# Block ends without a drain of GpSimd, and the last block's result loads issued by two engines

## The chip, the cores and the metric

The kernel runs on one core of one Trainium2 chip. The metric is the device time of one launch in microseconds. A core has five engines with instruction streams of their own: TensorE (PE in the profile, its weight loads PEld), VectorE (DVE), ScalarE (ACT), GpSimd (POOL) and SyncE (SP), which only issues transfers. They meet through semaphores.

## What is computed

Two transformer layers over x of shape (8, 512, 128), both with a mixture of eight experts as the feed-forward part:

```python
x = L0_attn_x                                   # (8, 512, 128)
x = x + _L0_attn_ref(_layernorm(x), ...)        # causal, 16 heads, latent keys and values
x = x + _L0_ffn_ref(_layernorm(x), ...)         # top-1 of 8 experts, capacity 768, gelu
x = x + _L1_attn_ref(_layernorm(x), ...)        # leaky relu, 16 heads, value size 64
x = x + _L1_ffn_ref(_layernorm(x), ...)         # top-2 of 8 experts, relu:
    mask = zeros_like(logits, bool).at[arange(n)[:, None], top_idx].set(True)
    gate = softmax(where(mask, logits, -inf))
    h = relu(einsum('td,edh->teh', xt, W1) + b1)
    y = einsum('teh,ehd->ted', h, W2) + b2
    out = einsum('ted,te->td', y, gate)
```

All of it is float32. For the top-2 layer every token has two expert results, each already multiplied by its gate, which are added to x at the very end.

## The kernel before

The program is written engine by engine. It is a row of nine blocks, and inside a block each engine has its own list of instructions with explicit semaphore waits; the order is the one written. In order of time the blocks are: attention of layer 0 (L187), the reciprocal root for the normalization (L1830), routing (L1333), experts (L1574), attention of layer 1 (L738), the root again (L1830), routing again (L1333), experts again (L1574), and the last block (L1751). x stays on chip throughout, as 32 tiles of 128 tokens by 128 features.

At the end of a block stands a barrier of all five engines. Before, it has this form: each of the four engines other than GpSimd executes a DRAIN that itself raises a "gather" semaphore, then waits for a "release" semaphore. GpSimd executes a DRAIN, waits for four arrivals, and raises the release. These instructions carry the line of their block.

In an expert block (`moe`), GpSimd first scatters the normalized tokens into per-expert slots in HBM (L1723: 32 tiles in layer 0, 2 times 32 in layer 1). SyncE loads weights and slots for each tile of 256 slots, TensorE, ScalarE and VectorE compute it, and GpSimd scatters the results of each tile to the rows of the buffer `results` in HBM with two indirect DMAs (L1733). After the last tile GpSimd waits until all of these have landed (L1739), and its block ends. Attention of layer 1 begins with loads of these rows, seven by ScalarE (L1104) and one by SyncE; GpSimd begins it with a memset (L847) and has its next work at L851.

The last block adds the two results of every token to x and stores x. ScalarE issues all 16 loads, two for each of the eight batches b; VectorE waits for both loads of a batch and adds one after the other (L1767); SyncE stores the batch (L1773) and waits for all eight stores in the end. One load or store is 128 partitions by 4 rows of 512 bytes, 256 KB. Transfers that ScalarE issues run on queue 10 of the profile, those of SyncE on queue 1.

Of the kernel before, what the change touches and what calls it, by code (L numbers as in the profile page):

```python
# [14 lines left out]
B = 8  # L15
TT = T // P
# [59 lines left out]
def attention0(nc, ctx, X, MV, RSTD, C, w, scratch, x_in):  # L76
# [49 lines left out]
    with buffers:  # L126
# [57 lines left out]
        ready = sem("ready")  # L184
        IDENTITY, STACKS = 7, 9

        with nc.Block() as block:  # L187

            @block.sync
            def _(sp):  # L190
# [411 lines left out]
def attention1(nc, ctx, X, MV, RSTD, C, w, scratch, ffn_out):  # L602
# [54 lines left out]
    with buffers:  # L657
# [77 lines left out]
        STACKED = 2 * 16 * sum(len(c) for c in COPIES)  # L735
        MROWS = 2 * 16

        with nc.Block() as block:  # L738

            @block.sync  # L740
            def _(sp):
# [514 lines left out]
def moe(nc, ctx, layer, X, MV, RSTD, C, w, xbuf, ybuf):  # L1256
# [8 lines left out]
    TOP = 1 if layer == 0 else 2  # L1265
# [9 lines left out]
    def sem(name):  # L1275
        return ctx.enter_context(nc.semaphore(L + name))

    U32, I32 = mybir.dt.uint32, mybir.dt.int32
    with buffers:
# [9 lines left out]
        with routing:  # L1289
# [24 lines left out]
            with (nc.psum_tensor(L + "xt_ps", [P, 2, T], F32) as XTP,  # L1314
# [15 lines left out]
                def sl(t, n):  # L1330
                    return bass.ds(t, n)

                with nc.Block() as block:  # L1333
                    @block.sync
                    def _(sp):
                        sp.dma_start(WR[:, :], w["router"]).then_inc(w_in, 16)
                        if layer == 1:
                            sp.dma_start(BR[:, :], w["br"].rearrange("(a e) -> a e", a=1)
                                         .broadcast_to([P, E])).then_inc(w_in, 16)
# [208 lines left out]
        with work:  # L1548
# [22 lines left out]
            biased = sem("biased")  # L1571
            NL = 4

            with nc.Block() as block:  # L1574
                @block.sync
                def _(sp):
                    def load(j, m, before):
# [167 lines left out]
        with nc.sbuf_tensor(L + "yg", [P, TOP, NT, D], F32) as YG:  # L1745

            rows_in = C["rows_in"]
            added = sem("added")
            stored = sem("stored")
            results = ybuf[0:TOP * B * T].rearrange("(k t p) d -> p k t d", k=TOP, p=P)  # L1750
            with nc.Block() as block:  # L1751
                @block.scalar
                def _(act):
                    for b in range(B):
                        tiles_of = slice(b * TT, (b + 1) * TT)
                        for k in range(TOP):
                            act.dma_start(YG[:, k, tiles_of, :], results[:, k, tiles_of, :]).then_inc(rows_in[b], 16)  # L1757

                @block.vector
                def _(dve):  # L1760
                    for b in range(B):
                        dve.wait_ge(rows_in[b], 16 * TOP)
                        for k in range(TOP):
                            if k:
                                dve.wait_ge(added, TOP * b + k)
                            of = slice(b * TT, (b + 1) * TT)
                            dve.tensor_tensor(X[:, of, :], X[:, of, :], YG[:, k, of, :], ALU.add).then_inc(added, 1)  # L1767

                @block.sync
                def _(sp):  # L1770
                    for b in range(B):
                        sp.wait_ge(added, TOP * (b + 1))
                        sp.dma_start(C["out"][:, b * TT:(b + 1) * TT, :],  # L1773
                                     X[:, b * TT:(b + 1) * TT, :]).then_inc(stored, 16)
                    sp.wait_ge(stored, 16 * B)
# [8 lines left out]
def fill_views(C):  # L1784
    views = []
    for buf, rows in ((C["xbuf"][0], E * CAP), (C["xbuf"][1], 2 * B * T + E * TS)):
        views += [buf[r:r + ZERO_ROWS].rearrange("(p c) d -> p c d", p=P) for r in range(0, rows, ZERO_ROWS)]
    views += [C["ybuf"][0][r:r + ZERO_ROWS].rearrange("(p c) d -> p c d", p=P) for r in range(0, B * T, ZERO_ROWS)]
    return views


def program(nc, a, out):
    with ExitStack() as ctx:
        def sb(name, shape, dt=F32):
            return ctx.enter_context(nc.sbuf_tensor(name, shape, dt))

        def sem(name):
            return ctx.enter_context(nc.semaphore(name))

        X = sb("x", [P, NT, D])  # L1800
        MV = sb("mean_var", [P, NT, 2])
        RSTD = sb("rstd", [P, NT])
        C = {
            "identf": sb("identf", [P, P]), "identb": sb("identb", [P, P], BF16),
            "mask4": sb("mask4", [P, T], BF16),
            "q_stack": sb("q_stack", [P, 2, PAIRS, T], BF16), "k_stack": sb("k_stack", [P, 2, PAIRS, T], BF16),
            "stats": sb("stats", [P, TT, 6]),
            "root": sb("root", [P, NT]), "root2": sb("root2", [P, NT]), "eps": sb("eps", [P, 1]),
        }
        scratch = [nc.dram_tensor(f"qk_scratch{i}", [B, 2, 2, PARTS, P // 2, T], BF16).ap() for i in range(2)]  # L1810


        xbuf = [nc.dram_tensor("x_slots0", [E * CAP + B * T, ROW], F32).ap(),
                nc.dram_tensor("x_slots1", [2 * B * T + E * TS, ROW], F32).ap()]
        ybuf = [nc.dram_tensor(f"results{i}", [NOWHERE + ZERO_ROWS, D], F32).ap() for i in range(2)]
        C["zero"] = sb("zero", [P, ZERO_ROWS // P, ROW])
        C["xbuf"], C["ybuf"] = xbuf, ybuf
        C["fills"] = fill_views(C)
        C["zeroed"] = sem("zeroed")
        C["loaded"] = [sem(f"loaded{i}") for i in range(DEPTH)]  # L1820
        C["rows_in"] = [sem(f"rows_in{b}") for b in range(B)]
        C["zero_set"] = sem("zero_set")

        x_in = a["L0_attn_x"].rearrange("b (t p) d -> p (b t) d", p=P)
        out_v = out.rearrange("b (t p) d -> p (b t) d", p=P)

        def rstd(tag):
            step = sem(f"{tag}_rstd_step")
            rooted = sem(f"{tag}_rooted")
            with nc.Block() as block:  # L1830
                @block.vector
                def _(dve):
                    dve.wait_ge(rooted, 1)
                    dve.reciprocal(RSTD[:, :], C["root"][:, :]).then_inc(step, 1)
                    dve.wait_ge(step, 1)
                    dve.tensor_tensor(C["root"][:, :], RSTD[:, :], RSTD[:, :], ALU.mult).then_inc(step, 1)
                    dve.tensor_scalar(C["root2"][:, :], MV[:, :, 1], EPS, None, ALU.add).then_inc(step, 1)
                    dve.wait_ge(step, 3)
                    dve.tensor_tensor(C["root"][:, :], C["root"][:, :], C["root2"][:, :], ALU.mult).then_inc(step, 1)
                    dve.wait_ge(step, 4)  # L1840
                    dve.tensor_scalar(C["root"][:, :], C["root"][:, :], -0.5, 1.5, ALU.mult, ALU.add)\
                        .then_inc(step, 1)
                    dve.wait_ge(step, 5)
                    dve.tensor_tensor(RSTD[:, :], RSTD[:, :], C["root"][:, :], ALU.mult).then_inc(step, 1)
                    dve.wait_ge(step, 6)

                @block.scalar
                def _(act):
                    act.activation(C["root"][:, :], MV[:, :, 1], ACT.Sqrt, bias=C["eps"][:, 0:1]).then_inc(rooted, 1)

        C["out"] = out_v
        attention0(nc, ctx, X, MV, RSTD, C,
                   {k[8:]: v for k, v in a.items() if k.startswith("L0_attn")}, scratch[0], x_in)
        rstd("ffn0")
        moe(nc, ctx, 0, X, MV, RSTD, C, {k[7:]: v for k, v in a.items() if k.startswith("L0_ffn")},
            xbuf[0], ybuf[0])
        attention1(nc, ctx, X, MV, RSTD, C,
                   {k[8:]: v for k, v in a.items() if k.startswith("L1_attn")}, scratch[1],
                   ybuf[0][0:B * T].rearrange("(t p) d -> p t d", p=P))
        rstd("ffn1")  # L1860
        moe(nc, ctx, 1, X, MV, RSTD, C, {k[7:]: v for k, v in a.items() if k.startswith("L1_ffn")},
            xbuf[1], ybuf[1])

# [36 lines left out]
```

## Time and profile before

| what | value |
|---|---|
| median of 3 runs | 1705.26 us (1704.53 to 1706.09) |
| the profiled execution | 1696.6 us |
| its span, first to last instruction | 1694.8 us |
| TensorE matmuls busy | 1301.0 us, 77% |
| VectorE / ScalarE / GpSimd busy | 900.9 / 775.1 / 807.7 us |
| mean granted TensorE clock | 0.885 |

The profiled execution is one launch under the hardware profiler; all terms read from the trace are parts of its 1694.8 us, and 1.8 us of its time lie outside. Instructions of the sequencers (DRAIN, semaphore instructions, branches, issues of transfers) are not counted as busy; in the rows below they carry a "q" behind the engine's name. A DRAIN is shown from the moment at which the engine reaches it to the moment at which it lets the engine go on.

### The profile page before, as it was taken

What the parts mean: (1) busy time and instruction counts of PE and PEld (TensorE: products, weight loads), DVE (VectorE), ACT (ScalarE), POOL (GpSimd) and SP (SyncE); (2) the same over time, 40 slices, a digit from 0 to 9 for tenths busy, and PEclk for the clock granted to TensorE, in tenths of its full rate; (3) what the DMA queues carried; (4) which work ended last, traced back from release to release, by engine and by line L of the source; (5) the groups of instructions that cost most, each with busy time, mean ns of one, the idle gap of its engine ahead of it and who ended that gap; (6) DMA issues with size and microseconds to landing.
All of it is one profiled execution on the core that took longest, in us unless ns stands there. A gap on an engine that the chain in (4) does not pass through costs nothing. (4 is left out here: it accounts for less than half of the span.)

```text
span 1694.8 us, 24631 instructions
## 1 busy us (share of the span) xinstructions
PE 1301.0 (77%) x8202; PEld 592.8 (35%) x8202; DVE 900.9 (53%) x1562; ACT 775.1 (46%) x1507; POOL 807.7 (48%) x861
## 2 busy tenths in 40 slices
PE   3798898897409931899999999999999740079991
PEld 1344444443408830222222222222222240068881
DVE  3667777772502215777777777867775051022223
ACT  1476767774204421365666565666556210033330
POOL 4233333331063421367676666767666406734441
PEclk9999999997559975699999999999999855589996
DMA  4233333310055742213131314141311104137765
GB/s 109 58 97 96 96 95 92 91 37 1 9 138 148 201 130 58 50 34 80 30 84 27 83 28 86 39 81 46 64 28 28 39 1 128 50 110 202 204 185 160
DMA packets 144571, 140.85 MB, mean 83 GB/s; under 512 B 24112, under 2 KB 118768, under 8 KB 141392
## 3 DMA queue, kind: packets, MB, share of 16 engines
q1 hardware_dynamic: 125216, 118.79, 28.8%
q0 software_dynamic: 7104, 14.66, 2.5%
q10 hardware_dynamic: 12144, 6.03, 1.3%
q8 instruction: 60, 0.98, 0.2%
q14 instruction: 47, 0.39, 0.1%
HBM read 98.17 MB, written 40.47 MB: 82 GB/s over the span
## 5 line engine op out<-in xcount | busy, mean ns | idle before, releaser
L876 POOL TENSOR_TENSOR A_prob_sums<-A_probs 128x1024 f32<-128x1024 f32 x128 | 302.5, 2364 | 185.1 <-ACT A_probs L1041 159.9
L932 DVE TENSOR_REDUCE A_neg_max<-A_work 128x2 f32<-128x1024 f32 x256 | 312.2, 1222 | 124.1 <-PE A_work L1149 123.0
L1041 ACT ACTIVATE A_probs<-A_scores 128x512 f32<-128x512 f32 x512 | 277.7, 596 | 178.4 <-PE A_scores L1138 174.3
L1163 PE MATMUL A_o<-A_probs,A_v 128*64 128x512 f32 x1024 | 276.6, 619 | 2.4 <-ACT A_ctxT L1050 2.4
L1673 ACT ACTIVATE F_hT<-F_hp,F_w 128x256 f32<-128x256 f32 x252 | 105.2, 470 | 300.3 <-PE F_hp L1641 298.8
L422 ACT ACTIVATE A_probs<-A_scores 128x512 f32<-128x512 f32 (+1 forms) x384 | 179.5, 521 | 74.2 <-PE A_scores L497 74.1
L1733 POOL DMA_INDIRECT results<-F_ys,F_xs x126 | 121.2, 962 | 163.5 <-DVE F_ys L1696 143.5
L1630 PE MATMUL F_tp<-identf,F_xs 128*128 128x128 f32 x126 | 26.3, 296 | 174.2 <-DMA F_xs<-x_slots 174.1
L1149 PE MATMUL A_work<-k_stack,q_stack 48*128 48x512 bf16 x512 | 106.0, 394 | 36.0 <-DMA k_stack<-qk_scratch 31.1
L1641 PE MATMUL F_hp<-F_xsT,F_w 128*128 128x256 f32 x504 | 123.4, 389 | 0.2
L1651 PEld LDWEIGHTS F_yp<-F_w,F_hT 128*128 128x128 f32 x1008 | 122.1, 192 | 3.1
L1651 PE MATMUL F_yp<-F_w,F_hT 128*128 128x128 f32 x1008 | 122.4, 275 | 0.0
L333 DVE TENSOR_REDUCE A_neg_max<-A_work 128x8 f32<-128x1024 f32 x64 | 78.5, 1226 | 82.4 <-PE A_work L515 82.4
L1690 DVE TENSOR_TENSOR F_y_biased<-F_yp,F_b 128x256 f32<-128x256 f32 x63 | 26.8, 425 | 166.0 <-PE F_yp L1651 166.0
L1684 DVE COPY F_xsT<-F_tp 128x256 f32<-128x256 f32 x63 | 26.5, 421 | 154.2 <-PE F_tp L1630 153.2
L1138 PE MATMUL A_scores<-q_stack,k_stack 64*128 64x512 bf16 x512 | 107.4, 388 | 0.0
L1723 POOL DMA_INDIRECT x_slots<-F_xn,F_slot x96 | 92.5, 964 | 29.6 <-issue 28.4
L497 PE MATMUL A_scores<-q_stack,k_stack 64*128 64x512 bf16 (+3 forms) x512 | 96.3, 314 | 13.0 <-ACT A_probs L422 7.8
L1138 PEld LDWEIGHTS A_scores<-q_stack,k_stack 64*128 64x128 bf16 x512 | 29.4, 93 | 208.9 <-issue 111.4
L1163 PEld LDWEIGHTS A_o<-A_probs,A_v 128*64 128x64 f32 x1024 | 50.9, 135 | 143.6 <-issue 89.5
L297 POOL TENSOR_SCALAR_AFFINE_SELECT A_probs<-A_probs 128x256 f32<-128x256 f32 x64 | 26.0, 406 | 150.5 <-ACT A_probs L422 150.5
L1641 PEld LDWEIGHTS F_hp<-F_xsT,F_w 128*128 128x128 f32 x504 | 93.2, 195 | 11.9 <-DVE F_xsT L1684 1.0
(211 smaller groups left out, 1976.2 us busy)
## 6 DMA issues: line engine op xcount, KB each, us to landing
A_recip<-A_recips SPq DMA_DIRECT2D x64, 256.0 KB, 4.0
F_w<-in_L_ffn_w SPq DMA_DIRECT2D x63, 258.0 KB
F_w<-in_L_ffn_w SPq DMA_DIRECT2D x63, 256.0 KB
qk_scratch<-A_qk_parts SPq DMA_DIRECT2D x64, 192.0 KB, 3.1
k_stack<-qk_scratch SPq DMA_DIRECT2D x192, 64.0 KB
x_slots<-zero SPq DMA_DIRECT2D x16, 520.0 KB, 3.8
F_xs<-x_slots SPq DMA_DIRECT2D x63, 130.0 KB
q_stack<-qk_scratch SPq DMA_DIRECT2D x32, 192.0 KB
```

The costliest lines, as they stand in the source:

```text
L422: act.activation(PT[:, s % 4, half, at:at + width], S[:, half, 0:width], ACT.Exp, scale=scale).then_inc(exp_done, 1)
L497: i = pe.matmul(S[:, half, at:at + T - kt * P], KA[r:r + KZ, b % 2, p, kt * P:(kt + 1) * P], QA[r:r + KZ, b % 2, p, kt * P:T], start=True, ...
L876: pool.tensor_tensor(PS[:, s % 3, c], PT[:, n % RING], PT[:, n % RING + 1], ALU.add)\
L932: dve.tensor_reduce(M[:, g % 2, v, 2 * i:2 * i + 2], WORK[:, m % 2], AX.X, ALU.max, negate=True).then_inc(w_free, 1)
L1041: act.activation(PT[:, n % RING, half, :], S[:, half, :], ACT.Exp, scale=scale).then_inc(exp_done, 1)
L1138: pe.matmul(S[:, half, :], KA[r:r + KZ, b % 2, p, v * P:(v + 1) * P], QA[r:r + KZ, b % 2, p, :], start=True, stop=True).then_inc(s_full, 1)
L1149: i = pe.matmul(WORK[:, m % 2, half, :], QA[r:r + KQ, b % 2, p, v * P:(v + 1) * P], KA[r:r + KQ, b % 2, p, :], start=True, stop=True)
L1163: i = pe.matmul(O[DV * half:DV * half + DV, :], V[:, kt, at:at + DV], PT[:, n % RING, half, :], start=(kt == 0), stop=(kt == TT - 1))
L1641: i = pe.matmul(HP[:, 2 * u + half, a * TS:(a + 1) * TS], W1[:, m, c * P:(c + 1) * P], XST[:, u, :], start=True, stop=True)
L1651: i = pe.matmul(YP[:, u, s * P:(s + 1) * P], HT[:, u, c, s * P:(s + 1) * P], W2[:, m, c, :], start=(c == 0), stop=(c == HC - 1))
L1673: act.activation(HT[:, u, c, :], HP[:, 2 * u + c // 2, (c % 2) * TS:(c % 2 + 1) * TS], func, bias=W1[:, m, H + c:H + c + 1]).then_inc(h_do ...
L1733: pool.indirect_dma_start(ybuf, bass.IndirectOffsetOnAxis(ap=XS[:, m, c, D:D + 1].bitcast(U32), axis=0), YS[:, u, c, :], None).then_inc(y_ ...
```

## The change

All nine blocks are opened with `no_gpsimd_drain=True`. In the built program the end of a block then reads: the four other engines execute a plain DRAIN, then a semaphore instruction that raises the gather semaphore, then the wait for the release; GpSimd has no DRAIN, only its wait for four arrivals and its release. The program has one DRAIN of GpSimd left, at its very start, where there were ten, and nine more semaphore instructions on each of the other four engines.

In the last block ScalarE issues only the first result (k = 0) of each batch; SyncE issues the second (k = 1) of all batches, and after these the stores. The semaphores are the same.

```diff
-        with nc.Block() as block:
+        with nc.Block(no_gpsimd_drain=True) as block:
...
             results = ybuf[0:TOP * B * T].rearrange("(k t p) d -> p k t d", k=TOP, p=P)
-            with nc.Block() as block:
+            with nc.Block(no_gpsimd_drain=True) as block:
                 @block.scalar
                 def _(act):
                     for b in range(B):
-                        tiles_of = slice(b * TT, (b + 1) * TT)
-                        for k in range(TOP):
-                            act.dma_start(YG[:, k, tiles_of, :], results[:, k, tiles_of, :]).then_inc(rows_in[b], 16)
+                        of = slice(b * TT, (b + 1) * TT)
+                        act.dma_start(YG[:, 0, of, :], results[:, 0, of, :]).then_inc(rows_in[b], 16)
...
                 @block.sync
                 def _(sp):
+                    for b in range(B):
+                        of = slice(b * TT, (b + 1) * TT)
+                        sp.dma_start(YG[:, 1, of, :], results[:, 1, of, :]).then_inc(rows_in[b], 16)
                     for b in range(B):
                         sp.wait_ge(added, TOP * (b + 1))
                         sp.dma_start(C["out"][:, b * TT:(b + 1) * TT, :],
```

SyncE's instructions at the end of the program, as a difference (F_yg is the tile of result rows, L1574 the end of the experts, L1751 the end of the last block):

```order
@@ -632,5 +632,6 @@
 L1594 DMA F_xs<-x_slots 128x2x130
 L1574 UNCONDITIONAL_BRANCH
-L1769 UNCONDITIONAL_BRANCH
-L1773 DMA out<-x 128x4x128 x8
+L1768 UNCONDITIONAL_BRANCH
+L1772 DMA F_yg<-results 128x4x128 x8
+L1775 DMA out<-x 128x4x128 x8
 L1751 UNCONDITIONAL_BRANCH
```

Eight loads of result rows stand ahead of SyncE's eight stores.

ScalarE's instructions at the same place:

```order
@@ -716,4 +716,4 @@
 L1574 UNCONDITIONAL_BRANCH
 L1752 UNCONDITIONAL_BRANCH
-L1757 DMA F_yg<-results 128x4x128 x16
+L1756 DMA F_yg<-results 128x4x128 x8
 L1751 UNCONDITIONAL_BRANCH
```

Its 16 loads have become 8; nothing else moves on any engine.

## Rows read from the trace of the kernel before

**Rows 1.** The chain that ended last, its shares by line.

```profile
by line: ACTq L1757 0.7%; DMA F_yg<-results 0.4%; DVE x L1767 0.1%; issue 0.0%
```

**Rows 2.** Instructions by line, block ends: count, ns min/median/max, first and last start.

```profile
L738 POOLq DRAIN  x1: 2501/2501/2501, 1347.1 to 1347.1; - x1
L738 DVEq DRAIN  x1: 24/24/24, 1358.3 to 1358.3; - x1
L1333 POOLq DRAIN  x2: 402/424/446, 427.8 to 1362.9; - x2
L1333 DVEq DRAIN  x2: 215/215/215, 462.0 to 1403.4; - x2
L1751 SPq COMPARE_BRANCH  x1: 38/38/38, 1694.5 to 1694.5; - x1
```

**Rows 3.** The same view of L1574, the end of both expert blocks.

```profile
L1574 POOLq EVENT_SEMAPHORE  x4: 17/17/17, 621.4 to 1670.5; - x4
...
L1574 DVEq DRAIN  x2: 461/464/466, 609.1 to 1658.3; - x2
L1574 POOLq COMPARE_BRANCH  x2: 38/38/38, 614.6 to 1663.7; - x2
L1574 POOLq DRAIN  x2: 6444/6525/6606, 614.7 to 1663.9; - x2
...
L1574 PEldq EVENT_SEMAPHORE  x2: 51/51/51, 621.5 to 1670.5; - x2
```

**Rows 4.** Timeline after layer 0's experts: start, us, instruction, [idle before, releaser].

```profile
621.57 0.12 POOL L847 MEMSET A_ones<- 128x32 f32 x1 [8.37 <-POOLq L1574]
644.00 2.12 POOL L851 TENSOR_TENSOR A_qk<-A_qk,A_qk_parts 128x1024 f32<-128x1024 f32 x1 [22.31 <-ACT A_qk_parts L1095]
...
621.57 1.28 ACT L1101 ACT_TABLE_LOAD   x1 [15.69 <-PEq L1574]
```

**Rows 5.** Stretches of the last block: length, five busy times, PEclk, DMA share, GB/s.

```profile
1671.00:1672.00 1.00, 0.00 (x0) 0.00 (x0) 0.00 (x0) 0.00 (x0) 0.00 (x0) 0.50 0.14 36
...
1672.00:1675.00 3.00, 0.00 (x0) 0.00 (x0) 0.52 (x1) 0.00 (x0) 0.00 (x0) 0.50 0.92 264
1675.00:1678.00 3.00, 0.00 (x0) 0.00 (x0) 1.79 (x4) 0.00 (x0) 0.00 (x0) 0.50 1.09 304
...
1683.00:1689.00 6.00, 0.00 (x0) 0.00 (x0) 3.34 (x5) 0.00 (x0) 0.00 (x0) 0.50 1.15 345
1689.00:1692.00 3.00, 0.00 (x0) 0.00 (x0) 2.08 (x4) 0.00 (x0) 0.00 (x0) 0.50 0.70 203
1692.00:1693.00 1.00, 0.00 (x0) 0.00 (x0) 0.12 (x1) 0.00 (x0) 0.00 (x0) 0.50 0.00 0
1693.00:1694.00 1.00, 0.00 (x0) 0.00 (x0) 0.00 (x0) 0.00 (x0) 0.00 (x0) 0.50 0.92 259
```

**Rows 6.** Timeline of GpSimd between two rounds of scatters; the group of all 96.

```profile
1446.16 0.18 POOL L1717 IOTA F_xn<- 128x32 int32 x1 [1.37 <-DMA x_slots<-F_xn,F_slot]
...
1446.77 0.99 POOL L1723 DMA_INDIRECT x_slots<-F_xn,F_slot  x1 [0.28 <-POOL F_xn L1719]
...
L1723 POOL DMA_INDIRECT x_slots<-F_xn,F_slot x96 | 92.5, 964 | 29.6 <-issue 28.4
```

**Rows 7.** Instructions of L1757, the issues of the result loads.

```profile
L1757 ACTq DMA_DIRECT2D F_yg<-results x16: 369/742/1594, 1670.6 to 1683.2; - x16
```

**Rows 8.** Stretches with loads alone, columns as in rows 5.

```profile
7.00:11.00 4.00, 2.58 (x6) 0.90 (x6) 1.18 (x3) 0.00 (x0) 3.45 (x1) 1.00 1.11 306
631.00:635.00 4.00, 1.11 (x4) 0.71 (x4) 0.14 (x1) 3.04 (x8) 0.00 (x0) 0.50 1.16 307
```

**Rows 9.** Stretches at the start of layer 1's attention, columns as in rows 5.

```profile
670.00:680.00 10.00, 4.98 (x17) 1.76 (x18) 6.93 (x7) 0.00 (x0) 0.00 (x0) 0.50 0.04 6
...
680.00:690.00 10.00, 8.49 (x14) 1.82 (x12) 6.77 (x9) 0.69 (x1) 0.86 (x4) 0.50 0.00 0
...
710.00:720.00 10.00, 9.84 (x49) 2.42 (x48) 8.08 (x10) 5.71 (x10) 5.43 (x3) 1.00 0.51 91
```

More of the change, by code:

```diff
@@ L1331, in sl @@
                     return bass.ds(t, n)
-                with nc.Block() as block:
+                with nc.Block(no_gpsimd_drain=True) as block:
                     @block.sync
@@ L1572, in moe @@
             NL = 4
-            with nc.Block() as block:
+            with nc.Block(no_gpsimd_drain=True) as block:
                 @block.sync
@@ L1750, in moe @@
             results = ybuf[0:TOP * B * T].rearrange("(k t p) d -> p k t d", k=TOP, p=P)
-            with nc.Block() as block:
+            with nc.Block(no_gpsimd_drain=True) as block:
                 @block.scalar
@@ L1829, in rstd @@
             rooted = sem(f"{tag}_rooted")
-            with nc.Block() as block:
+            with nc.Block(no_gpsimd_drain=True) as block:
                 @block.vector
```

## The prediction, made before the changed kernel ran

> **What bounds the kernel now.** The change touches only the ends of the nine blocks and the whole of the last one, so the busy shares of the whole span tell little here, and I read the end first. The chain that ended last is short: it consists of the ScalarE issues of the result loads, one wait for the last of them, and two additions [rows 1]. Before that chain stands a barrier, so the next view is the one that lists every instruction of a line, read for the lines at which blocks end. At a block's end GpSimd runs a DRAIN, then waits for the four other engines, then releases them. The reader is to look at two numbers there: how long GpSimd's DRAIN takes, and whether the other engines arrived before or after it.
>
> In seven of the nine blocks the DRAIN is over before the last engine arrives. At the end of the second attention it drains at 1347.1 for 2501 ns, and VectorE arrives at 1358.3; the first attention ends alike. In the two routing blocks it drains for 402 and 446 ns at 427.8 and 1362.9, and VectorE comes at 462.0 and 1403.4; in the two blocks of the reciprocal root and in the last block GpSimd has no work at all, and SyncE, which waits for the last store until 1694.5, ends the last one [rows 2]. These seven DRAINs are hidden behind VectorE or SyncE and are worth nothing.
>
> In the two expert blocks (L1574) it is the other way round. The other four have arrived at 609.1 at the latest (VectorE, 466 ns) in layer 0 and 1658.3 in layer 1. GpSimd leaves its last wait at 614.6 and 1663.7, and then stands in the DRAIN for 6606 and 6444 ns; its semaphore instructions follow at 621.4 and 1670.4 or so, and all engines go on at 621.5 and 1670.5 [rows 3]. In this stretch nothing runs on any engine: GpSimd's next instruction waits 8.4 us for L1574 and ScalarE's 15.7 [rows 4].
>
> The last block is read in stretches of its own. It moves 24 transfers of 256 KB, which is 6.29 MB: 16 loads, 8 stores. The DMA engines carry 304 GB/s while only loads run (1675 to 1678), 345 GB/s when loads and stores mix (1683 to 1689), then 203, 0 and 259 GB/s in the last five microseconds, where each piece waits for the one before [rows 5]. So for most of this block it is the transfers that set the time, and not their issuing; the ends are set by the chain load, add, store.
>
> **The change, part by part.** First, the DRAINs of the expert blocks. Ahead of each, GpSimd waits at L1739 and on the branch of L1574 for the semaphores of its scatters, so that all the data has landed when the DRAIN starts; without it the semaphore instruction can start where the DRAIN starts now. This gives 6.606 + 6.444 = 13.05 us, plus about 0.05 for the step from the DRAIN to the next instruction: **13.1 us off the path**. All five engines restart together from these barriers, no transfer is under way, and the work behind them is the same, so what comes later shifts as a whole.
>
> Does the work of the DRAIN turn up again in GpSimd's next instruction? The nearest row says no: between the two rounds of scatters of layer 1 GpSimd waits for 32 scatters to land and starts an IOTA 1.37 us after the end of the last one, with no DRAIN between [rows 6]; the scatter behind it takes 0.99 us, against 0.96 on the mean of all. And if it did, it would be covered: after layer 0 GpSimd has one MEMSET of 0.12 us and then nothing until 644.00, which is 22.31 us of waiting for ScalarE [rows 4]; after layer 1 it has nothing but the last barrier. If that cover were gone, the 13.1 us would be back in full.
>
> Second, the form of the barrier. An engine now drains and then sends its arrival in a separate semaphore instruction, where before the DRAIN itself sent it. Such an instruction takes 17 to 51 ns [rows 3]. At each of nine barriers the last engine to arrive pays one; at 0.05 us each, with the step between instructions, that is **+0.4 us**. The lower bound is 0, since the waits of the four engines overlap; the upper is 0.1 each, 0.9 us. The seven hidden DRAINs are put at nothing, covered by the VectorE and SyncE work named above.
>
> Third, the last block. ScalarE issues 8 loads and SyncE 8, where ScalarE issued 16. The issues before take 369 to 1594 ns, 742 in the median [rows 7]; at the 304 GB/s of the loads alone 256 KB are carried in 0.86 us. So the median issue is shorter than the transfer it starts, and I read the long ones as issues held up by full queues. Halving them saves the transfers nothing in the steady state. What changes is the order. SyncE's eight loads now stand ahead of all stores in SyncE's program and queue. Loads go first, about half from each queue, and stores come behind. From 1672 on (36 GB/s in the microsecond before, so 6.25 MB are left) I take 304 GB/s for everything: 20.6 us, the end of transfers at 1692.6 where it is 1694.0 now, which is **-1.4 us**. The cause would be that the last loads land near 1686 and the last additions and the last store's issue run while earlier stores are still being carried, so the hole at 1692 to 1693 is filled. VectorE keeps up: an addition pair takes 1.42 us, and two loads take 1.7. The good bound is 345 GB/s throughout, 18.1 us, -3.9. The bad bound keeps the first three microseconds at 264 GB/s, takes 304 for the other loads (3.37 MB, 11.1 us) and 259 for stores alone (2.10 MB, 8.1 us): 22.2 us, the end at 1694.2, +0.2. I choose 304 since loads are two thirds of the bytes and both other rows of loads alone have it: 306 GB/s with SyncE's queue only (7 to 11 us) and 307 with both queues (631 to 635) [rows 8]. By these two rows a second issuing engine does not raise the rate.
>
> The Trainium skill has the rule for that last point, in "DMA: Bandwidth & Descriptors", section "Issuing engines are not separate DMA queues": issuing on several engines at once saves only sequencer time. By that, the trace agrees (306 against 307), and the rule alone would make this part 0 us rather than -1.4; it speaks against the second half of the change.
>
> Sum: -13.1 + 0.4 - 1.4 = **-14.1 us**. The profiled execution took 1696.6 us, with a span of 1694.8, so its changed twin should have about 1682.5 and a span near 1680.7. The median of the runs shown is 1705.26, 8.7 above the profiled one; every term is a difference on the path, so I carry it over: **1691.2 us**.
>
> **The rivals.** A, the last block gives nothing: the order costs the mix of loads and stores (345 GB/s) as much as the filled hole gives. For it: the mixed rows are the fastest of the block [rows 5]. Then -12.7, 1692.6 us. The skill's rule above stands beside this one.
>
> B, the clock: TensorE runs at half its clock (0.50, the 1.2 GHz level) from before 670 until past 700 while it is already 50 to 85% busy, and at 1.00 by 710 [rows 9]. If the rise does not shift with the work in this and in the later stages, some 2 to 5 us are given back: about 1694.7.
>
> C, only one of the stalls goes, or half of each: -7.6, 1697.7 us. For it is that the profile does not show what a DRAIN of 6.5 us does; against it the IOTA of rows 6.
>
> D, the change does not do what it says: GpSimd's semaphore instruction is held until the same housekeeping is done. Then only -1.0 is left: 1704.3 us. Against it, the wait behind the 32 scatters ended without such a pause [rows 6].
>
> E, **slower than before**: without DRAINs the bookkeeping of descriptors piles up, and each later scatter costs more. The place is the 64 scatters at the start of layer 1's experts, which GpSimd alone paces, at (92.5 + 29.6) / 96 = 1.27 us each [rows 6]. From 14.1 / 64 = 0.22 us more for each, nothing is won; at 0.3 us more, 19.2 - 14.1 gives +5.1, 1710.4 us. Against it: the second round of 32 follows the first without any DRAIN and starts with 0.99 us and a gap of 0.28.
>
> **How the numbers follow.** Forecast 0.55; A 0.22; B 0.07; C 0.05; D 0.06; E 0.03; the remaining 0.02 is a last block better than -3.9. The likeliest is 1691.2. Its own range is 1705.26 - 13.1 - 3.9 = 1688.3 to 1705.26 - 13.1 + 0.9 + 0.2 = 1693.3, widened by 2 for the clock and for the run. The range that should hold 8 in 10 takes in A and B and part of C: 1686 to 1698. A measurement of this kernel tells about 0.2% (3.4 us) from no change. Faster by more: all but D and E, 0.91; within: D, 0.06; slower: 0.03.
>
> **What would show each step.** In the changed profile L1574 has no GpSimd DRAIN, and all engines go on within 0.3 us of GpSimd's last wait; ScalarE's loads of attention 1 start near 615, and the MEMSET after layer 0 is short. The idle time of ScalarE's table load falls from 15.7 to about 9. If the stall has moved, it stands as idle time before the MEMSET or before the semaphore instructions (C, D). GpSimd's scatters should keep 0.96 us with 0.30 between (E). In the last block both queues carry loads at about 304 GB/s for some 13.7 us, then stores alone; the time from the release of the barrier to the last landing is now 24 us and should be 22.5. If it is 24 or more, A holds. A rise of the clock to 1.00 more than 4 us later, against the start of attention 1, would be B. The prediction is wrong above all if the semaphore instruction of GpSimd takes over the wait.

## The result, and the profile after

| | before | changed |
|---|---|---|
| median of 14 runs each | 1702.83 us | 1691.18 us |
| ratio of the runs, 95% interval | | 0.9927 (0.9905 to 0.9948) |
| profiled execution | 1696.6 us | 1688.16 us |
| its span | 1694.8 us | 1686.4 us |

The ratio says 12.4 us less (8.9 to 16.2); the forecast was 14.1 less and 1691.2 us. The 14 runs of before have a median of 1702.83 where the forecast started from 1705.26, the median of three of them.

The first view is that of the instructions of L1574 in the changed kernel, the one of [rows 3]: count, ns min/median/max, first and last start.

```profile
L1574 ACTq EVENT_SEMAPHORE  x4: 17/17/17, 607.2 to 1663.0; - x4
...
L1574 POOLq EVENT_SEMAPHORE  x4: 17/17/17, 616.0 to 1663.0; - x4
...
L1574 POOLq COMPARE_BRANCH  x2: 38/38/38, 615.8 to 1662.7; - x2
```

GpSimd's DRAIN is gone, and its semaphore instructions come 0.2 us behind its last branch, where they came 6.8 us behind it in [rows 3]. The four other engines now have four semaphore instructions each (an arrival and a wait at two barriers), and they had two. The same places in the changed kernel's timeline, which answer to [rows 4]:

```profile
616.17 0.12 POOL L847 MEMSET A_ones<- 128x32 f32 x1 [1.72 <-POOLq L1574]
638.42 2.12 POOL L851 TENSOR_TENSOR A_qk<-A_qk,A_qk_parts 128x1024 f32<-128x1024 f32 x1 [22.12 <-ACT A_qk_parts L1095]
...
616.17 1.28 ACT L1101 ACT_TABLE_LOAD   x1 [9.05 <-PEq L1574]
```

ScalarE's table load waits 9.05 us where it waited 15.69. The memset is no longer than before, and from it to L851 there are 22.25 us, against 22.43 before: attention starts 6.6 us nearer to the last scatter, and nothing of that is handed back at its start. The scatters, where rival E lived, are the same to the digit: the group of all 96 has the last row of [rows 6] again, 92.5 us busy, 964 ns each and 29.6 us idle before them.

The last block, in stretches of the changed kernel (columns as in [rows 5]; the barrier before it is released at 1663.0 and ScalarE's last load ends at 1679.8):

```profile
1664.00:1666.00 2.00, 0.00 (x0) 0.00 (x0) 0.00 (x0) 0.00 (x0) 0.00 (x0) 0.50 0.69 197
1666.00:1670.00 4.00, 0.00 (x0) 0.00 (x0) 2.14 (x4) 0.00 (x0) 0.00 (x0) 0.50 1.16 307
1670.00:1678.00 8.00, 0.00 (x0) 0.00 (x0) 5.74 (x9) 0.00 (x0) 0.00 (x0) 0.50 1.18 290
1679.00:1684.00 5.00, 0.00 (x0) 0.00 (x0) 2.57 (x4) 0.00 (x0) 0.00 (x0) 0.50 1.15 345
```

The loads run first, in the end at 290 GB/s, then the stores at 345. The hole of [rows 5] at 1692 to 1693 is filled: VectorE's last additions end at 1681.7, while stores are being carried until 1685.6. SyncE's store issues are long now (up to 1718 ns, where those of before took 372 to 388), which I read as waiting in a full queue:

```profile
L1775 SPq DMA_DIRECT2D out<-x x8: 553/1626/1718, 1671.4 to 1681.7; - x8
```

**Where the 8.4 us between the two profiles lie.** A block is measured from one release of GpSimd's barrier to the next. Seen so, the two traces give (us):

| block | before | changed | difference |
|---|---|---|---|
| attention of layer 0 | 422.55 | 423.47 | +0.92 |
| root, twice | 3.47, 3.48 | 3.52, 3.52 | +0.09 |
| routing, twice | 35.69, 41.83 | 35.74, 41.89 | +0.11 |
| experts, layer 0 | 159.08 | 152.66 | -6.42 |
| attention of layer 1 | 736.96 | 738.96 | +2.00 |
| experts, layer 1 | 266.75 | 262.56 | -4.19 |
| last block | 24.28 | 23.32 | -0.96 |

The experts of layer 1 give 4.2 where 6.5 left with the DRAIN, and attention of layer 1 is 2.0 longer. Two readings were open. Either one launch differs from the next by so much in these blocks (theory S), or part of the DRAIN's work is paid later in another place (theory R). The experiments begin there.

### The profile page after: what moved, and what is told of

It reads as the page before. It is cut to its first block and busy times, and to the rows that moved or that the text cites. A ratio compares the mean times of both kernels' runs of the same rounds, so it can differ in the third digit from the quotient of the medians.

```text
span 1686.4 us, 24626 instructions
## 1 busy us (share of the span) xinstructions
PE 1298.9 (77%) x8170; PEld 595.0 (35%) x8202; DVE 903.5 (54%) x1562; ACT 774.7 (46%) x1507; POOL 807.1 (48%) x861
## 5 line engine op out<-in xcount | busy, mean ns | idle before, releaser
L333 DVE TENSOR_REDUCE A_neg_max<-A_work 128x8 f32<-128x1024 f32 x64 | 78.4, 1225 | 82.7 <-PE A_work L515 82.6
L497 PE MATMUL A_scores<-q_stack,k_stack 64*128 64x512 bf16 (+3 forms) x512 | 97.1, 313 | 14.1 <-ACT A_probs L422 8.0
L1723 POOL DMA_INDIRECT x_slots<-F_xn,F_slot x96 | 92.5, 964 | 29.6 <-issue 28.4
## 6 DMA issues: line engine op xcount, KB each, us to landing
F_w<-in_L_ffn_w SPq DMA_DIRECT2D x63, 258.0 KB, 3.5
```

The costliest lines, as they stand in the source:

```text
L497: i = pe.matmul(S[:, half, at:at + T - kt * P], KA[r:r + KZ, b % 2, p, kt * P:(kt + 1) * P], QA[r:r + KZ, b % 2, p, kt * P:T], start=True, ...
```

## The experiments

### One half of the change at a time

e1 takes the nine barriers alone, e2 the last block alone, e3 the barriers of the two expert blocks alone.

```diff
 # e1: before.py, all nine blocks
-with nc.Block() as block:
+with nc.Block(no_gpsimd_drain=True) as block:
 # e2: after.py, all nine blocks
-with nc.Block(no_gpsimd_drain=True) as block:
+with nc.Block() as block:
 # e3: before.py, L1574 only
-            with nc.Block() as block:
+            with nc.Block(no_gpsimd_drain=True) as block:
```

> All nine blocks end without GpSimd's DRAIN; the last block is the one of before (16 loads by ScalarE). Theory S (the two DRAINs of L1574 are the only ones on the path, and their 6.6 and 6.4 us leave for good): 12 to 13 us less than before, ratio about 0.9927; in the profile the stretch from GpSimd's last wait to the release shrinks from 6.8 to 0.3 us at both expert blocks, the last block stays at 24.3 us, and the lengths of the other blocks differ from before only as two launches of one kernel differ, without a sign of their own. Theory R (part of the DRAIN's work is paid later: the changed kernel's layer-1 expert block shrank by 4.2 us instead of 6.4 and its attention of layer 1 grew by 2.0): the same 4.2 and +2.0 come again, and the gain is 8 to 10 us.

> DRAINs of GpSimd kept in all blocks; only the last block's loads are split between ScalarE and SyncE. By the changed kernel's profile the last block takes 23.3 us for 24.3: 1.0 us less, ratio 0.9994; by the forecast 1.4 less; by rival A nothing. The DRAINs at L1574 are 6.4 to 6.6 us again. Theory R has attention of layer 1 near 737 us here, theory S has it anywhere in the scatter of the other runs (737 to 739).

> Only the two expert blocks (L1574) end without GpSimd's DRAIN, the seven other blocks and the last block's loads are as before. Theory: the same as with all nine, 12.5 to 13.1 us less than before, since the other seven DRAINs lie behind VectorE or SyncE; the separate arrival instructions at the seven other barriers are gone, which gives 0.05 us each back (root blocks 3.47 us as before instead of 3.52). Rival: the seven are worth something of their own (the DRAIN of 2.5 us at the end of attention of layer 1 above all); then this kernel is 1 to 3 us slower than e1.

| | median us | ratio to before (1703.63), 95% | less by |
|---|---|---|---|
| e1, nine barriers | 1689.74 | 0.9908 (0.9876 to 0.9940) | 15.7 us |
| e2, last block | 1704.42 | 1.0017 (0.9995 to 1.0039) | -2.9 us |
| e3, two barriers | 1690.99 | 0.9928 (0.9903 to 0.9953) | 12.3 us |

The intervals are 10.2 to 21.1 us less for e1, 8.0 to 16.5 less for e3, and for e2 from 0.9 less to 6.6 more. e1's gain lies above the 12 to 13 us expected, and of theory R's pattern one half came again: its experts of layer 1 are 4.6 us shorter than before (262.1), but its attention of layer 1 is 1.1 shorter (735.8) and not 2.0 longer. e2's attention of layer 1 took 740.9, outside what either theory had said. The two gains expected of e2, 1.0 us and by the forecast 1.4, lie just outside its interval.

The gain of the change is the barriers' and, of these, that of the two at L1574: e3 has all of it within the intervals. These times are too coarse to exclude the rival of e3, that the seven other DRAINs are worth 1 to 3 us (e3's median is 1.25 us above e1's); the rows of L738 below do so for the longest of them. The last block alone cannot be told from nothing by the time of the whole kernel. By its own length it can: 24.28, 23.77, 23.83 and 23.77 us with the old loads (before, e1, e3, e6), and 23.32, 22.74, 23.20, 23.19, 23.15 and 23.44 with the new ones (changed, e2, e4, e5, e11, e12). The means are 23.91 and 23.17, so it gives 0.7 us. The block of before that the forecast started from, 24.28, is the longest of its kind.

e3 also shows something that nobody had forecast. Its attention of layer 1 still ends with a DRAIN of GpSimd, and here are its rows at L738 (the DRAIN before stands in [rows 2], with 2501 ns):

```profile
L738 POOLq DRAIN  x1: 9059/9059/9059, 1346.6 to 1346.6; - x1
...
L738 DVEq DRAIN  x1: 24/24/24, 1357.8 to 1357.8; - x1
```

It has grown by 6.56 us, by what the DRAIN of L1574 took in layer 0, though 727 us had passed since. So there is a debt, and it does not vanish in time; it waits for the next DRAIN. Here VectorE arrives only at 1357.8 and it costs nothing. In the last block of e3 the same happens: its DRAIN, 34 ns in the kernel before, takes 6436 ns, beside the transfers.

The 2501 ns before are no debt: no indirect DMA had been issued since the DRAIN at L1574. GpSimd's own last multiplication (L884, 1.26 us from 1347.03) was under way when that DRAIN was reached at 1347.1; the trace does not show what fills the rest of its time.

### What the DRAIN works through

Five kernels put explicit DRAINs of GpSimd at places where the number of indirect DMAs since the last DRAIN, or the time since then, differs.

```diff
 # e4: after.py, between the two rounds of scatters of layer 1
                             pool.wait_ge(scat, 16 * NT * k)
+                            pool.drain()
+                            pool.drain()
 # e5: after.py, attention of layer 1, ahead of L851
                     pool.wait_ge(hi_done, b + 1)
+                    if b == 0:
+                        pool.drain()
 # e6: before.py, and e12: after.py, behind the 64 scatters of layer 1
+                    if layer == 1:
+                        pool.wait_ge(scat, 16 * NT * TOP)
+                        pool.drain()
 # e9: after.py, start of the last block
+                @block.gpsimd
+                def _(pool):
+                    pool.drain()
```

> The changed kernel with two explicit DRAINs of GpSimd, one right after the other, put between the two rounds of 32 scatters of layer 1, behind the wait for the landing of the first round. Theory H (a DRAIN of GpSimd costs about 6.5 us whenever indirect DMAs went before, whatever their number, and only the first one): 6.4 to 6.6 us and then 0.04 us, the kernel 6.5 us longer than the changed one. Rival N (it grows with the indirect DMAs since the last DRAIN; there were 80 and 142 before L1574's two): about 2 to 3 us after 32 in layer 1. Rival C (each DRAIN costs 6.5): 6.5 twice.

> The changed kernel with one explicit DRAIN of GpSimd in attention of layer 1, right behind its wait for ScalarE ahead of its first real work (L851): about 23 us after the last scatter of layer 0 has landed, with 80 indirect DMAs since the start. The runs so far: 6.61 us after 80, 9.22 us after 112, and in e3 the DRAIN at the end of attention of layer 1 grew from 2.50 to 9.06, by 6.56, although 740 us had gone by. Theory P (a DRAIN works through every indirect DMA issued since the last DRAIN, 0.0825 us for each, whenever it comes): 6.6 us again, in full on the path of attention's start. Rival T (what it waits for goes on in time by itself): well under 1 us, since 23 us have gone by.

> The kernel of before (all DRAINs kept) with one more wait and DRAIN of GpSimd between the 64 scatters and the 78 result scatters of layer 1. Theory P at 0.0825 us per indirect DMA: 64 x 0.0825 = 5.3 us for the new DRAIN, 78 x 0.0825 = 6.4 us for the one at the end of the block. There the kernel of before, with 142 since the last DRAIN, also took 6.44 us where the plain count gives 11.7; so either only the last 78 of 142 were left to work through (then both numbers hold: 5.3 and 6.4) or the cost is bounded near 6.5 (but e4's 9.22 speaks against that). If the DRAIN has a fixed cost, the new one shows 6.4 as well.

> The changed kernel with one explicit DRAIN of GpSimd at the start of the last block, where it is covered: 222 indirect DMAs since the start and no DRAIN before. The DRAINs so far took 5.29 us after 64, 6.43 after 78, 6.61 after 80, 9.22 after 112, 0.0826 us each, and 6.44 us after 142, which is the time of 78. Theory W (whenever 128 are on record, 64 of them are dropped without a DRAIN: 142 leaves 78): 222 leaves 94, 7.8 us. Rival X (the record is dropped modulo 64 only once, or bounded): 128 x 0.0826 = 10.6, or 18.3 us for the plain count. The time of the kernel stays within 1 us of the changed one for all of them, if the DRAIN is under 22 us.

> The changed kernel with a wait and one DRAIN of GpSimd behind the 64 scatters of layer 1: 144 indirect DMAs since the start, no DRAIN before. e9 showed 6.45 us after 222, the time of 78, where dropping 64 at every 128 would have given 7.8. Theory Y (what is dropped, is dropped once the result scatters of layer 1 are on their way; until then every indirect DMA counts): 144 x 0.0826 = 11.9 us. Theory Z (something is dropped when about 128 are on record): 80 left, 6.6 us, or 16 left, 1.3 us. In each case the DRAIN is on the path and the kernel that much longer than the changed one.

The DRAINs, each by the view of its line. First e4's two:

```profile
L1717 POOLq DRAIN  x1: 9224/9224/9224, 1450.5 to 1450.5; - x1
...
L1718 POOLq DRAIN  x1: 34/34/34, 1459.8 to 1459.8; - x1
```

e5's, 23.6 us after GpSimd's wait for the last result scatter had ended:

```profile
L852 POOLq DRAIN  x1: 6611/6611/6611, 648.7 to 648.7; - x1
```

GpSimd's timeline of e5 right behind it. L851 of before is L853 here, and its idle time is 29.70 us, where it was 22.31; 6.6 of the 7.4 us more are the DRAIN:

```profile
655.38 2.12 POOL L853 TENSOR_TENSOR A_qk<-A_qk,A_qk_parts 128x1024 f32<-128x1024 f32 x1 [29.70 <-issue]
```

e6's new one and its two at L1574 (6433 is that of layer 1); then e9's; then e12's:

```profile
L1729 POOLq DRAIN  x1: 5286/5286/5286, 1488.7 to 1488.7; - x1
...
L1574 POOLq DRAIN  x2: 6433/6522/6611, 617.9 to 1663.1; - x2
```

```profile
L1770 POOLq DRAIN  x1: 6447/6447/6447, 1677.0 to 1677.0; - x1
```

```profile
L1729 POOLq DRAIN  x1: 9224/9224/9224, 1493.4 to 1493.4; - x1
```

| indirect DMAs since the last DRAIN | DRAIN, us | where | per DMA, ns |
|---|---|---|---|
| 0 | 0.034 | e4, the second | |
| 64 | 5.286 | e6 | 82.6 |
| 78 | 6.433 | e6, end of experts 1 | 82.5 |
| 80 | 6.606, 6.611 | before; e5, 23 us after the last landing | 82.6 |
| 112 | 9.224 | e4 | 82.4 |
| 142 | 6.444, 6.436 | before, end of experts 1; e3, last block | (78 at 82.6) |
| 144 | 9.224 | e12 | (112 at 82.4) |
| 222 | 6.447 | e9 | (78 at 82.7) |

Up to 112 the law is plain: 0.0825 us for each indirect DMA since the last DRAIN. It is neither a fixed cost (theory H: e6's 5.3 and 6.4, both as expected) nor something that goes on by itself in the meantime (rival T of e5 fell: 6.61 us after 23 us of idleness). Of e4, all three numbers were wrong: I had counted only the 32 scatters just issued, and forgotten that the 80 of layer 0 had not been drained in this kernel; 112 was the answer. Rival C fell with the second DRAIN at 0.034. Every indirect DMA here moves 128 rows, one for each partition, so no run tells a cost for each DMA from one for each row.

Beyond 128 some drop out. e9's expectation (7.8) and both of e12's (11.9; 6.6 or 1.3) were wrong. One rule fits all rows, but it was found after them and no run tests it: when the count reaches 128, the oldest phase on record goes as a whole, 32 scatters of layer 0, then its 48 results, then the 64 scatters of layer 1. For 142 this leaves 128 - 64 + 14 = 78; for 144, 128 - 32 + 16 = 112; for 222, 128 - 32 + 32 - 48 + 48 - 64 + 14 = 78. What makes the oldest phase one piece stays open. Whatever drops them costs nothing that shows: no indirect DMA of the changed kernel behind the first of a layer takes more than 1.00 us.

e12's expectation had one more thing wrong, that its DRAIN is on the path. Behind the 64 scatters GpSimd waits for the first tile's results in any case. This is its first result scatter in e12, where the DRAIN of 9.2 us lies within an idle time that was 14.84 us before, without it:

```profile
1506.57 0.97 POOL L1737 DMA_INDIRECT results<-F_ys,F_xs  x1 [14.51 <-DVE F_ys L1696]
```

So the same debt is free at one place and bare at another: e4's 9.2 us between the two rounds of scatters lengthened its experts of layer 1 to 271.3 us, while e12's, with the same 9.2 us a little later, took 260.9.

Each of the kernels e4 to e9 and e12 has a single time: 1704.46, 1704.27, 1695.27, 1690.96, 1696.43, 1702.01 and 1694.67 us. The launches of before lie between 1692.1 and 1713.7, so nothing is concluded from these times. e9 is no proof of its "within 1 us of the changed one" either, at 1702.01; its last block, 23.17 us against 23.15 in e11, shows that the DRAIN was covered.

For the change the point is where the debt is paid. In the changed kernel there is no later DRAIN of GpSimd, so it is not paid inside the kernel. This speaks against the mechanism of theory R: the work shows in the DRAIN instruction, and neither the scatters nor the passing of time pay for it.

### The order of loads and stores in the last block

Of e7, e8 and e10 only added lines are shown; the loads for both k stand in one loop on ScalarE, and SyncE's own loads and stores are gone.

```diff
 # e7 (EARLY = 0), e8 (EARLY = 4), in the last block of after.py; e10 (EARLY = 2) in the kernel of e3
+                def store(eng, b):
+                    eng.wait_ge(added, TOP * (b + 1))
+                    eng.dma_start(C["out"][:, b * TT:(b + 1) * TT, :],
+                                  X[:, b * TT:(b + 1) * TT, :]).then_inc(stored, 16)
 # ScalarE: all 16 loads, then
+                    for b in range(EARLY, B):
+                        store(act, b)
 # SyncE: no loads, then
+                    for b in range(EARLY):
+                        store(sp, b)
                     sp.wait_ge(stored, 16 * B)
```

> The changed kernel, but ScalarE issues all 16 loads of the last block and behind them all 8 stores; SyncE only waits. Theory O (the order is what helps: loads first, stores behind; two queues of loads are a loss, 290 GB/s in the changed kernel against 304 for one queue): loads end 15.4 us after the barrier, stores alone at 345 GB/s take 6.1, the last block 22.2 us where the changed kernel has 23.3 and the kernel before 24.3. Rival Q (two issuing engines are what helps): 24 us or more.

> The changed kernel, but ScalarE issues all 16 loads and behind them the last four stores; SyncE issues the first four stores as their sums are ready. Theory O with the mixed rate (345 GB/s where loads and stores run together on two queues): loads end 16 us after the barrier, the last addition and the last store's start run beside three held stores, the last block takes 21.7 us. Rival Q: 24 us or more. If mixing gives nothing over one queue, 22.2 as in the run before this one.

> Only the two expert blocks end without the DRAIN; in the last block ScalarE issues all 16 loads and behind them the last six stores, SyncE the first two stores. Steady loads alone ran at 290 GB/s on one queue (e7) as on two (changed kernel), stores alone and mixes at 345, so two stores among the loads save 0.3 us over none, and six held back (1.57 MB, 4.6 us) cover the last additions, about 3 us. Theory: last block 22.8 us, the kernel as e3 or the changed one less 0.5 us, ratio about 0.992 to before. Rival: the stores that go early delay the last loads as in e8, last block 23.4 or more.

e7, everything on ScalarE's queue, in stretches (the barrier is released at 1665.7):

```profile
1667.00:1669.00 2.00, 0.00 (x0) 0.00 (x0) 0.00 (x0) 0.00 (x0) 0.00 (x0) 0.50 0.94 278
1669.00:1671.00 2.00, 0.00 (x0) 0.00 (x0) 1.07 (x2) 0.00 (x0) 0.00 (x0) 0.50 0.82 234
1672.00:1681.00 9.00, 0.00 (x0) 0.00 (x0) 6.92 (x10) 0.00 (x0) 0.00 (x0) 0.50 1.17 292
1682.00:1687.00 5.00, 0.00 (x0) 0.00 (x0) 2.09 (x4) 0.00 (x0) 0.00 (x0) 0.50 1.14 342
```

e8, four stores among the loads (released at 1671.0):

```profile
1682.00:1690.00 8.00, 0.00 (x0) 0.00 (x0) 4.60 (x8) 0.00 (x0) 0.00 (x0) 0.50 1.15 342
1690.00:1694.00 4.00, 0.00 (x0) 0.00 (x0) 1.68 (x3) 0.00 (x0) 0.00 (x0) 0.50 0.62 181
```

e10, two of them (released at 1653.5); the mix, then stores alone. Its loads alone had run at 292 GB/s from 1655 to 1662:

```profile
1663.00:1667.00 4.00, 0.00 (x0) 0.00 (x0) 2.77 (x4) 0.00 (x0) 0.00 (x0) 0.50 1.15 342
...
1670.00:1674.00 4.00, 0.00 (x0) 0.00 (x0) 2.23 (x4) 0.00 (x0) 0.00 (x0) 0.50 1.15 342
```

The last blocks take 23.37 us (e7), 23.60 (e8) and 22.28 (e10), where 22.2, 21.7 and 22.8 were expected. e7 shows that one queue of loads and two run alike in the long run, 292 and 290 GB/s. By that, the trace agrees with the rule of the Trainium skill that the prediction cited ("DMA: Bandwidth & Descriptors", "Issuing engines are not separate DMA queues"). So the order of theory O is what fills the hole, and rival Q, which asked for 24 us or more, falls; but the 304 that I took for one queue was a short stretch. That is why 22.2 was missed: e7's loads end 16.0 us behind the release and its last one has landed at 17.1, where 15.4 was said. At the start neither kernel is ahead for long: e7 has 278 GB/s from 1.3 to 3.3 us behind its release and then 234, the changed kernel 197 from 1.0 to 3.0 us behind its own and then 307, and after 10 us each has moved 2.5 MB. So a second issuing engine gave nothing that shows. In e8 the last load lands 19.4 us behind the release, where it does so at 17.3 in the changed kernel; I read this as the four early stores holding it back. The end is the old chain of load, add, store at 181 GB/s, as in [rows 5]. e10 lies between and has both, the mix at 342 and stores left for the end.

As a whole kernel, e10 has 0.9912 (0.9880 to 0.9943) and a median of 1686.47 beside 1703.49 for before; the changed kernel, run again as e11 on the same chip, has 0.9911 (0.9881 to 0.9941) and 1688.49.

> The changed kernel a second time, for the lengths of its blocks. Theory S: the two expert blocks at 152 to 158 and 258 to 263 us, attention of layer 1 in 734 to 742, ratio 0.992. Theory R (part of the gain is paid back in attention of layer 1): attention of layer 1 at 739 or more again.

So e10's last block is 0.9 us shorter in one profile each (the six with the changed order take 22.74 to 23.44), and its time is not distinguishable from the changed kernel's. In e11 the expert blocks take 155.04 and 263.27 us and attention of layer 1 738.17. Theory S had all but the upper bound of 263 for the second expert block; theory R's bound of 739 was missed by 0.8, which alone decides little.

### How much one launch differs from the next

Attention of layer 0, which the change touches only at its end, took 419.8 to 432.4 us in the profiles of e1 to e12 and the two above. Attention of layer 1 took 733.9 to 740.9 with the DRAINs of L1574 (before, e2, e6), and 735.8 to 748.2 without them, e5 with its added DRAIN left out. The granted clock goes with this: from about 70 us on it was at its lower level for 20.5 us in the shortest but one attention of layer 0 (422.3, e6) and for 45.4 to 45.5 in the three longest (430.3, 430.5 and 432.4, in e12, e9 and e5). The +2.0 of the changed profile lies well within this scatter, and so do the 2.3 us missing in the experts of layer 1: without their DRAIN these took 258.0 to 263.3 us in nine kernels, and before, with its 6.49 taken off, 260.3.

The block lengths alone do not exclude that one to three microseconds come back somewhere. In the mean the nine have 261.2 us, 1.7 more than the three with the DRAIN (before, e2, e6) less 6.49, and attention of layer 1 has 740.2 in ten kernels without the DRAINs against 737.3 in three with them. Both differences are small beside the scatter of one block, 5 and 12 us. Theory R had said a gain of 8 to 10 us, and the ratios of e1 and e11 (from 10.2 and 10.1 us on) just exclude that; those of e3 and of the first runs (from 8.0 and 8.9 on) do not.

## Why the prediction was right, point by point

- **The DRAINs of L1574, -13.1 us: right.** The stretch from GpSimd's last branch to the next engine's start fell from 6.8 to 0.3 us in both blocks, and e3 alone brings 12.3 us. The four ratios of kernels without these DRAINs and without another experiment in them (changed, e1, e3, e11) say 12.4, 15.7, 12.3 and 15.2 us, 13.9 in the mean, each with 4 to 5 us to both sides. They contain the small terms below (+0.4 and -0.7) where a kernel has them, and confirm 13.1 only to a few microseconds.
- **That nothing of it comes back: right, for a better reason than the one given.** I leaned on the IOTA of rows 6 and on cover. The runs show that the work is the DRAIN's own and is put off to the next DRAIN. A microsecond or two by some other way is not excluded, as said above. Rival C fell, and D with it, since the semaphore instruction follows at once.
- **The seven hidden DRAINs, 0: right.** Even 9.06 us at L738 stayed hidden in e3, over at 1355.7 where VectorE arrives at 1357.8. The times of e1 and e3 do not differ beyond their intervals, but these would also admit 1 to 3 us.
- **The form of the barrier, +0.4: right.** Root and routing blocks are each 0.04 to 0.06 us longer in the changed kernel and at their old length in e3. That is four of the nine barriers; in the long blocks so little cannot be seen.
- **The last block, -1.4: the mechanism was right, the size was off.** It gave 0.96 in the profile and 0.74 in the mean. The term that was mis-sized is the rate: "304 GB/s for everything". Sustained loads run at 290, stores alone at 345. The 307 of rows 8 was itself a mean over a fall; the last two microseconds of that stretch (633 to 635) have 291 GB/s, and the last one behind the 306 beside it (10 to 11 us) has 291 too. For the bytes of the last block the errors cancel, which is luck: 4.19 / 0.290 + 2.10 / 0.345 = 14.5 + 6.1 = 20.6 us, the number of the prediction. Of the 0.66 us that are missing from 1.4, 0.29 lie in the changed block, 23.17 in the mean where 24.28 - 1.4 = 22.88 was said. A slow start accounts for as much: 3.0 us behind the release 0.39 MB had been moved, where the sum has 0.48. The other 0.37 lie in the block of before, 24.28 in the profile that was read and 23.91 in the mean. Rival A (no gain) fell by the lengths of the block, not by the time of the kernel.
- **Rival B, the clock:** in the changed profile the clock rises to its upper level at 695.5, 79.4 us after the release of the barrier, and before at 701.9, which is 80.5 us after it. Each time it falls back once and rises again at 702.3 and 708.8, 86.3 and 87.3 us after the release, and stays up for more than 600 us. In this pair the rise moved with the work. But the first rise came 59.6 to 80.5 us after that release in the fourteen profiles, with and without DRAINs, so a loss of 2 us would not stand out; nothing shows one.
- **Rival E, costlier scatters: fell**, with 92.5 us for the 96 scatters in both.
- **The level.** 1691.2 was hit to 0.02 us by luck, since two errors cancelled: before was 1702.83 in the larger number of runs, 2.4 us below the start of the forecast, and the medians differ by 11.7 us where 14.1 was said.

## What to carry to other kernels

In this kernel a DRAIN of GpSimd at the end of a block pays 0.0825 us for every indirect DMA issued since the DRAIN before it, up to 112 of them, even if all have landed. Where the engine has already waited for their semaphores and arrives last, that wait is bare; where it arrives early, or where it would wait for other work in any case, the DRAIN costs nothing. At an end of a kernel that is bound by transfers, put loads first and keep back enough stores to cover the last load, addition and store. The order gained 0.7 us here; how many stores to keep back rests on one profile each of e7, e8 and e10.

## What the runs showed of the hardware that I had not expected

- The DRAIN's 82.5 ns for each indirect DMA, held for 727 us until the next DRAIN, 34 ns when nothing is on record and the engine has no work of its own under way, and the drop-outs beyond 128: 142, 144 and 222 indirect DMAs take the time of 78, 112 and 78.
- In packets of 512 bytes, loads alone keep 290 to 292 GB/s on one queue or two, stores alone and a mix of both 342 to 345. The slow part is the loads, not the mixing.
